# A fused vision tower: the attention's v product moves from slot 8 to slot 1 of the pixel loop, and from PSUM bank 5 to bank 7

**Profile.** One profiled execution on the slowest core, in us unless ns is written; L12 is line 12 of the kernel. 1 busy time (PEld: TensorE's weight loads), 2 busy tenths in 40 slices (PEclk: granted clock), 3 DMA queues, 4 the chain that ended last, 5 costly groups with the idle time before them and its releaser, 6 DMA issues. The chain is left out here.

```text
span 2935.2 us, 60950 instructions
## 1 busy us (share of the span) xinstructions
PE 2607.9 (89%) x19420; PEld 2324.1 (79%) x19420; DVE 2165.8 (74%) x5313; ACT 1441.2 (49%) x3197; POOL 1300.6 (44%) x1954
## 2 busy tenths in 40 slices
PE   2789999999999999999999999999999985999970
PEld 2688888888888888888888888888888874877760
DVE  4457777777777777777777777777777665777765
ACT  0245555555555555555555555555555542565544
POOL 2334444444444444444444444444444441666565
PEclk9589999999999999999999999999999997999985
DMA  6535444444444444444444444444444304777758
GB/s 215 180 137 180 154 155 152 155 147 144 144 148 150 148 149 145 150 148 150 149 144 144 144 144 144 144 144 144 144 144 167 131 16 150 268 270 267 266 189 344
DMA packets 158413, 484.78 MB, mean 165 GB/s; under 512 B 24224, under 2 KB 63648, under 8 KB 154016
## 3 DMA queue, kind: packets, MB, share of 16 engines
q1 hardware_dynamic: 129744, 438.11, 43.0%
q0 software_dynamic: 13248, 36.72, 3.2%
q10 hardware_dynamic: 15344, 9.00, 1.0%
HBM read 428.69 MB, written 110.76 MB: 184 GB/s over the span
## 5 line engine op out<-in xcount | busy, mean ns | idle before, releaser
L729 ACT ACTIVATE score_weights_or_pooled<-bank 128x512 f32<-128x512 f32 x448 | 353.0, 833 | 433.2 <-PE bank L539 390.9
L509 PE MATMUL bank<-score_weights_or_pooled,x_image 128*128 128x64 f32 x4096 | 519.9, 272 | 0.6 <-DVE h_turned L1040 0.6
L509 PEld LDWEIGHTS bank<-score_weights_or_pooled,x_image 128*128 128x128 f32 x4096 | 505.5, 195 | 0.8 <-DVE h_turned L1040 0.8
L539 PEld LDWEIGHTS bank<-attn_spread,x_turned 128*128 128x128 f32 x4096 | 478.6, 194 | 14.8 <-issue 6.6
L539 PE MATMUL bank<-attn_spread,x_turned 128*128 128x64 f32 x4096 | 482.8, 276 | 0.0
L1035 DVE BATCH_NORM_STATS2 bn_pixels<-x_turned 128x6 f32<-128x256 f32 x1024 | 379.8, 415 | 123.4 <-ACT x_turned L729 109.4
L729 ACT ACTIVATE x_turned<-bank 128x512 f32<-128x512 f32 x512 | 305.6, 597 | 321.4 <-PE bank L498 318.9
L932 DVE TENSOR_REDUCE feats<-feats_pixels 128x64 f32<-128x1024 f32 x248 | 300.5, 1212 | 116.6 <-DMA feats_pixels<-in_x 116.6
L498 PE MATMUL bank<-ident,x_image 128*128 128x128 f32 x2048 | 315.4, 277 | 3.9 <-DVE score_weights_or_pooled L1029 1.3
L842 ACT ACTIVATE attn_exp<-bank,minus_max 128x256 f32<-128x256 f32 x512 | 238.2, 472 | 127.1 <-DVE minus_max L1099 127.0
L498 PEld LDWEIGHTS bank<-ident,x_image 128*128 128x128 f32 x2048 | 255.0, 147 | 46.8 <-issue 15.4
(11 more groups left out here) (265 smaller groups left out, 5280.9 us busy)
## 6 DMA issues: line engine op xcount, KB each, us to landing
x_image<-in_x SPq DMA_DIRECT2D x128, 1024.0 KB, 8.1
feats_pixels<-in_x SPq DMA_DIRECT2D x248, 512.0 KB, 4.2
layer_weights<-expert_weights_split SPq DMA_DIRECT2D x111, 512.0 KB, 6.1
rows_by_expert<-spare_rows SPq DMA_DIRECT2D x206, 264.0 KB, 4.9
rows<-rows_by_expert SPq DMA_DIRECT2D x37, 528.0 KB, 6.9
sums<-expert_sums SPq DMA_DIRECT2D x8, 2048.0 KB, 23.3
expert_weights_split<-q_masked SPq DMA_DIRECT2D x18, 512.0 KB, 3.1
out_dram<-sums ACTq DMA_DIRECT2D x8, 1024.0 KB, 5.6
```

What stands on the lines that cost most here:

```text
L509: last = mm(banks[2 + q % 2][:, (g % GPQ) * SH:(g % GPQ + 1) * SH], pixels(c, g), G[:, c, g * LPG:(g + 1) * LPG, :], start=(c == 0), stop= ...
L539: last = mm(banks[i % 2][:, (g % GPQ) * SH:(g % GPQ + 1) * SH], XT[:, g, c * P:(c + 1) * P], A[:, g, :, :], start=True, stop=True)
L729: return act.activation(out, in_, ACT.Copy)
```

**Old kernel.**

- median of 3 runs: 2940.36 us (2937.23 to 2952.45)
- the profiled execution: 2937.23 us, its span 2935.2 us
- mean granted TensorE clock: 0.961
- TensorE matmuls busy (PE): 2607.9 us (89%)
- TensorE weight loads busy (PEld): 2324.1 us (79%)
- VectorE busy (DVE): 2165.8 us (74%)
- ScalarE busy (ACT): 1441.2 us (49%)
- GpSimd busy (POOL): 1300.6 us (44%)

**Task.**

```python
normed = (x - mu) / jnp.sqrt(var + EPS) * ln_gamma + ln_beta
qkv = normed @ W_qkv.T
q, k, v = jnp.split(qkv, 3, axis=-1)
q, k, v = (to_heads(q), to_heads(k), to_heads(v))          # 8 heads of 32
gate = jax.nn.sigmoid(to_heads(x @ W_gate.T + b_gate))
scores = jnp.einsum('bhid,bhjd->bhij', q, k) * D ** (-0.5)
attn = jax.nn.softmax(scores, axis=-1)
out = jnp.einsum('bhij,bhid->bhjd', attn, v) * gate
return x + out @ W_final.T + b_final
```

**Patch.** The eight matmuls of v are issued in slot 1, after the pair's turning and pixel scores, instead of slot 8, and they write bank 7 instead of bank 5. VectorE takes them in slot 2 instead of slot 9. The scores of head 1, the first to write bank 7 after that, wait for VectorE to have taken v. Slot 8 has then no attention product.

```diff
                 def attn_v(a):
-                    tokens_of(5, WA, 2 * C, NT, av_made)
+                    tokens_of(7, WA, 2 * C, NT, av_made)
...
                 def attn_scores(a, h):
                     if h == 0:
                         wait(pe, ak_taken, at(a, CH, CH))
-                    elif h >= 2:
+                    elif h == 1:
+                        wait(pe, av_taken, at(a, 1, 1))
+                    else:
                         wait(pe, as_exped, at(a, HEADS * LH, (h - 1) * LH))
...
                                 if T: g_taken(t, 5)
                                 attn_k(a)
-                            if p == 8: attn_v(a)
+                            if p == 1: attn_v(a)
                             if p in SCORE_SLOTS: attn_scores(a, SCORE_SLOTS.index(p))
...
                 def take_v(a):
                     wait(dve, av_made, at(a, 1, 1))
-                    dve.tensor_tensor(V[:, :, :, :].rearrange("p l h d -> p l (h d)"), halved(5),
+                    dve.tensor_tensor(V[:, :, :, :].rearrange("p l h d -> p l (h d)"), halved(7),
                                       vb_row[:, :].unsqueeze(1).to_broadcast([P, LH, C]), ALU.add).then_inc(av_taken, 1)
...
                         if B:
-                            if p == 9: take_v(a)
+                            if p == 2: take_v(a)
                             if p == 11: scale_v(a, 0)
```

**Effect.** The edit cost 1.1% of the run time.

The kernel after the change takes 2978.8 us (median; 2959.77 to 2981.66), the kernel before 2942.82 us (2937.23 to 2952.45): ratio 1.0111, 95% interval 1.0083 to 1.014. It is 36 us slower.

A forecast was written before the change was run, and what follows sets the result against it. TensorE was taken to set the pace in the pixel-pair slots. With nothing removed and no new wait, the terms summed to 0 to -1.5 us on 2940, giving 2939 us, between 2930 and 2951.

The forecast's parts named there:

- TensorE is full in the slots: Sixteen pixel-pair slots: TensorE busy 31.89 of 32 us, so it sets the pace and order matters only where it waits.
- The new wait of head 1's scores: TensorE, head 1's scores waiting for v: the wait comes some two slots after VectorE's addition of the bias.
- the exponential of head 0 stays in time: Before head 2's scores: the moved addition delays the chain 0.26 us, less than the 0.52 us to spare.
- The strongest other side that the prediction named: Chain of maximum, exponential, scores: addition lands whole, TensorE waits 0.67 us in 32 images, +21 us, 2961 us; slower: 0.07.
- Further on VectorE is 0.67 us less late in slots 9 to 11.: VectorE, slots 9 to 11: with the bias addition moved to slot 2, it runs 0.67 us less late.
- so the gain ends there: VectorE, slot 12: it waits 0.38 us for ScalarE again, which ends the 0.67 us gain of slots 9 to 11.
- TensorE's wait for v_scaled stays: TensorE's one wait on VectorE in this stage, 11.7 us in 25 images, was to remain as it was.
- The one gain in the sum: Last image, without pixel work: v may fill a gap, saving under 1.5 us once.

**Why the prediction was wrong.**

The prediction was no change, 2939 us (2930 to 2951), and the kernel became 36 us slower, 2942.82 to 2978.8 us.

**The main cause.** The eight v matmuls (1.95 us) moved to slot 1, where VectorE has nothing to catch up and had waited 1.33 us for turned pixels in that slot. They delay everything that VectorE is fed from slot 2 on by about 1.7 us. From slot 3 to slot 10 VectorE works without a gap, so the late start is carried through; in the old place, slot 8, the same matmuls fell where VectorE was 0.75 us behind the turned pixels, and gave it time to catch up to 0.30 us. The lateness ends as TensorE's wait for v_scaled, 1.34 us an image instead of 0.47 us, and the loop's image takes 72.2 us instead of 71.4 us. With the early v in the loop's 28 images alone the kernel was 23 us slower (ratio 1.008). With two feature sums of 1.20 us each moved out of VectorE's gapless stretch and v still early, the wait was 0.49 us, the image 71.36 us and the kernel 2948.95 us (ratio 1.0026).

**Right: TensorE is full in the slots, and the move as such costs it nothing there.** It was busy 31.91 of 32 us after, 31.89 us before, and none of its waits inside the slots was new. The new wait of head 1's scores never showed: with v early but in bank 5 and that wait gone the kernel took 2977.68 us.

**Right in its outcome: the exponential of head 0 stays in time.** The prediction set 0.26 us of delay by the addition against 0.52 us of spare time, and TensorE did not wait. But its sum was not what happened: head 0's maximum came 1.57 us later, and the scores of head 2, held up by the same v matmuls, 1.72 us later (10.88 and 12.60 us behind the first turned pair), so that the spare time was 0.67 us. The strongest other side that the prediction named, the addition's full 0.67 us in each image, came to 21 us, near the 23 us of the loop, but that nearness is luck: with v early and the addition put back into slot 9 the kernel took 3025.93 us, more and not less.

**The step that failed: "Further on VectorE is 0.67 us less late in slots 9 to 11."** Moving the addition ahead was to leave VectorE earlier there. The prediction moved the addition in VectorE's program and left the rest of its timeline where it was. It had itself written that TensorE's slots 2 to 8 start 1.8 us later, but asked of that only whether TensorE would wait. VectorE's work in those slots is fed by them. Its end is the later start minus what is taken out: 1.72 us late at head 4's maximum, less 0.67 us for the addition, makes 1.05 us; measured 1.13 us at head 5's maximum. So it was later, not less late.

**The step behind it: by slot 12 VectorE waits 0.38 us for ScalarE again, "so the gain ends there", and with it whatever happened earlier.** The idle 0.38 us was read as a point at which VectorE is in step with TensorE again. But ScalarE's x_turned of slot 11, which it waited for, stands in program order behind the exponential of head 5, which waits for VectorE's maximum. After the change that exponential waited 1.61 us instead of 0.42 us, and x_turned, which had 0.16 us to spare before, came 0.86 us later; VectorE still shows an idle gap of 0.33 us, and is 0.86 us late behind it. A gap in front of an instruction forgets earlier lateness only if what ended it did not depend on that lateness.

**That TensorE's wait for v_scaled stays was then wrong as well**: it grew by 0.87 us and the image by 0.82 us, 23 us in the loop. The one gain in the sum, up to 1.5 us in the last attention, doesn't show either: its wait for v_scaled fell from 1.60 to 0.84 us, but the stretch up to its last product took 44.9 us instead of 44.4 us, parts of both at the lower clock.

**The rest of the 36 us.** The profiled executions differ by 42.2 us; that of the kernel before lay 5.6 us under its median. In them the kernel after was 7.8 us ahead before any v product was made, which has nothing to do with the change. The first attention took that back: its wait for v_scaled was 2.06 us instead of 1.36 us, and the granted clock fell to 0.50 behind it. The loop brought 22.9 us, and images 30 and 31 18.7 us; there TensorE ran at 0.50 for some 20 us each after waiting 2.75 and 1.78 us.

Does the change bring these falls? In the first attention the traces, one of each kernel, say yes: the clock fell there in all four traces whose wait was 2.06 us or more (the kernel after, v early in bank 5, v early with a late addition, v early outside the loop alone), and in none of the four with 1.36 us or less. Among these last is the kernel with v early and the feature sums moved. In images 30 and 31 it is open. The profiled execution of the kernel before waited 2.02 and 1.79 us there and kept its clock; a kernel with v in its old place and only the feature sums moved waited 1.99 and 1.80 us and lost it, 80.7 and 77.4 us for the two images. So such a fall there does not need the change. What all the falls together add to the median is not shown: with v early outside the loop alone the ratio was 1.0013 (0.9988 to 1.0038).

The Trainium skill ("TensorE: Matmul & The Clock Gate", Part 1) says that the gate follows how busy the PE array has been recently and that its lower state is half the rate. The traces agree: behind waits of TensorE of 1.55 to 2.75 us whole windows of 10 us stand at 0.50 with 50 matmuls in them, against 78 at 1.00. The Trainium skill ("Perfetto Trace Analysis", "Optimization Strategy") advises to find the gaps of the engine in question and the semaphore that ends each. Here that names v_scaled at once in the trace of after; before the change the same gap was 0.47 us, and its length alone did not tell that it would grow one for one with VectorE's lateness.

**What to carry to other kernels.**

When work moves on the engine that sets the pace, follow what it feeds: an engine busy without a gap for a stretch ends that stretch as late as it starts, less what is taken out of it. Filler work on the pace-setting engine was free here where the follower was behind (slot 8), and cost 0.8 us an image ahead of the follower's gapless stretch (slot 1). And an idle gap resets a timeline only if the instruction that ended it does not wait, in its own engine's program order, for the late engine.

**What the runs showed of the hardware that was not expected.**

TensorE's granted clock fell to half behind waits of under 2 us, though not behind each of them. With v early and its addition late, the loop waited about 1.86 us for v_scaled in every image; five of them had a stretch at granted clock 0.50 and took 80.7 to 81.3 us, the others 72.8 us. In the kernel after, with 1.34 us a wait, the granted clock was 1.00 from 300 us to the end of the loop. With v early in the loop alone, one image fell behind a wait of 1.55 us and took 80.7 us; the kernel after had 1.56 us in the same place and kept its clock. So a new wait had a price beyond its length: some 8 us for each such fall in the loop, against 0.5 us for the longer wait itself. That the wait brings the fall is read from their order in the traces; no run changed the length of a wait and nothing else.
